# Three banks and a second copying engine in the layernorms, a reordered pipeline in the unit heads, and a retrieval that reads its operands in place

## The chip, the cores and the metric

The kernel runs on one core of one Trainium2 chip. The metric is the device time of one execution in microseconds (us). The kernel before takes 2199.98 us, the median of three runs (2199.41 to 2201.23).

A core has five engines with a queue of instructions each: TensorE (PE, matrix products; its weight loads are shown apart as PEld), VectorE (DVE), ScalarE (ACT), GpSimd (POOL) and SyncE (SP). They meet only at semaphores: an instruction waits until a counter has reached a value, and raises another when it is done. SBUF is the working memory, PSUM the memory that TensorE writes, in eight banks of 512 fp32 columns over 128 partitions.

## The reference, cut to what matters

The program is a network of eight blocks on 32 sequences of 141 tokens with 128 features: `h = h + block(_layernorm(h))`, eight times, each with another block. Two parts of it are touched, the normalization that stands before every block, and the fifth block, an attention with a decay and without softmax:

```python
def _layernorm(x, axis=-1, eps=1e-05):
    m = jnp.mean(x, axis=axis, keepdims=True)
    v = jnp.var(x, axis=axis, keepdims=True)
    return (x - m) / jnp.sqrt(v + eps)
...
v_w = basis @ v_coeffs.T
o_w = basis @ o_coeffs.T
q = _l2norm(x @ shared_q_w)          # x / max(sqrt(sum x*x), 1e-12), over the 128 features
k = _l2norm(x @ shared_k_w)
v = x @ v_w
# q, k, v: (4, 32 sequences) heads of 32 features
scores = jnp.einsum('bhqd,bhkd->bhqk', q, k)
scores = scores * decay[h] ** clip(k_pos - q_pos - 1, 0) * (k_pos > q_pos)
retrieved = jnp.einsum('bhqk,bhkd->bhqd', scores, v)
return retrieved @ o_w.T * out_scale
```

## The kernel before, in words

`h` stays in SBUF for the whole program, features on the partitions, tokens in a row (4512 columns, 141 per sequence). Each stage is one block of per-engine programs; between two stages all engines meet at a barrier, so a stage's time adds to the total directly. Everything is fp32, and each matrix product is issued as two matmul instructions.

**Layernorm** (`layernorm`, eight calls; seven treat four units, the one at 508 us a single unit). A unit is eight sequences, cut into four pairs of two (282 columns). For each pair TensorE multiplies with a centring matrix (`means`, L323, into `cent_ps`, two banks in turn). ScalarE copies every centred pair to SBUF (L373) and squares the even ones (L372); GpSimd squares the odd ones from the copy (L362). TensorE averages the squares (`variances`, L332, four pairs in four column strips of 32), ScalarE takes the root (L377), VectorE the reciprocal (L389), TensorE spreads it over the partitions (`spread`, L342, four strips of 32 rows), and VectorE multiplies (L397). TensorE's order is means(0), means(1), variances(0), means(2), spread(0), variances(1), and so on; ScalarE takes the root of a unit after the copies of the next one. A mean waits until ScalarE is through with the same bank.

**Unit heads** (`unit_heads`). For each pair GpSimd copies the tokens to a padded tile `xs`, TensorE projects to q and k (`project`, L1572) and to v (L1578), ScalarE copies q out (L1621), VectorE k (L1642) and v (L1644), GpSimd squares both (L1560), TensorE sums them (`lengths`, L1598), ScalarE takes the root (L1625), VectorE floors it and takes the reciprocal (L1655, L1657), TensorE spreads it (`spread`, L1589), and VectorE multiplies (L1651). Four sequences (two pairs) make a round, there are eight rounds, written as a hardware loop. In a round TensorE does project(u) for both pairs, then spread(u-1) for both pairs, then lengths(u); v of one pair has one PSUM tile, which VectorE has to empty before the next pair's v.

**Retrieval** (`decay_retrieval`), again a hardware loop, two sequences per turn. GpSimd copies q and k (L1727) and v (L1729) of a sequence to fixed tiles. TensorE makes the scores of two heads, then of the other two (`score`, L1741, 32 rows by 71 columns of the array each); VectorE multiplies them with the decay, two heads at a time (`weigh`, L1792). `retrieve` (L1753) makes the product with v (71 rows by 32 columns each), ScalarE copies it out (L1782), `product` (L1759) multiplies with `o_w`, VectorE adds to `h` (L1799). The score tile exists once: the next sequence's first two heads wait for weigh of this sequence's first two heads, and so with the second two.

## Time and profile before

| | us |
|---|---|
| median of 3 runs | 2199.98 |
| the profiled execution's own time | 2198.91 |
| its span | 2197.2 |
| VectorE busy in the span | 1596.0 (73%) |
| TensorE busy in the span | 1623.9 (74%) |
| ScalarE busy in the span | 1365.0 (62%) |

The span is one profiled execution, first instruction to last. The share of busy time is an average over stages that have different limits, so the parts of the change are read in their own stages: the unit heads lie at 1168 to 1249 us, the retrieval at 1249 to 1351 us, the layernorms start at 65, 317, 508, 595, 1141, 1351, 1723 and 2121 us. In a timeline row the first number is the start in us, the second the duration, and the bracket says how long the engine had been idle and who released it. A row of the use by stretch gives the stretch, its length, the busy time of PE, PEld, DVE, ACT and POOL with their instructions, then PEclk, the DMA's share and GB/s. PEclk is the share of full clock that TensorE was granted: 1.00 is 2.4 GHz, 0.50 is 1.2 GHz.

### The profile page before, as it was taken

What the parts mean: (1) busy time and instruction counts of PE and PEld (TensorE: products, weight loads), DVE (VectorE), ACT (ScalarE), POOL (GpSimd) and SP (SyncE); (2) the same over time, 40 slices, a digit from 0 to 9 for tenths busy, and PEclk for the clock granted to TensorE, in tenths of its full rate; (3) what the DMA queues carried; (4) which work ended last, traced back from release to release, by engine and by line L of the source; (5) the groups of instructions that cost most, each with busy time, mean ns of one, the idle gap of its engine ahead of it and who ended that gap; (6) DMA issues with size and microseconds to landing.
All of it is one profiled execution on the core that took longest, in us unless ns stands there. A gap on an engine that the chain in (4) does not pass through costs nothing. (4 is left out here: it accounts for less than half of the span.)

```text
span 2197.2 us, 43130 instructions
## 1 busy us (share of the span) xinstructions
PE 1623.9 (74%) x14668; PEld 1115.7 (51%) x14668; DVE 1596.0 (73%) x4082; ACT 1365.0 (62%) x3365; POOL 663.1 (30%) x1014
## 2 busy tenths in 40 slices
PE   3799997997645555655557698766666799999975
PEld 1488873444512222222224465655555478888853
DVE  5556658997589888988846554799999456666644
ACT  1258773452169999999971202399999466666640
POOL 2135544443130000000013222166666233333322
PEclk8799998997679999999998656899999799999995
DMA  5000020000000000000000000000000000000001
GB/s 151 7 9 14 14 80 32 29 20 1 1 6 1 1 1 1 1 1 1 1 1 0 0 0 0 5 10 10 10 10 9 1 1 1 1 1 2 1 1 42
DMA packets 28995, 26.44 MB, mean 12 GB/s; under 512 B 11170, under 2 KB 23120, under 8 KB 28672
## 3 DMA queue, kind: packets, MB, share of 16 engines
q1 hardware_dynamic: 27360, 22.26, 3.4%
q8 instruction: 108, 1.77, 0.3%
q0 software_dynamic: 864, 1.43, 0.3%
q14 instruction: 87, 0.71, 0.1%
q10 hardware_dynamic: 576, 0.26, 0.0%
HBM read 16.96 MB, written 2.34 MB: 9 GB/s over the span
## 5 line engine op out<-in xcount | busy, mean ns | idle before, releaser
L1397 PE MATMUL f_sum_ps<-f_value,f_cols 128*32 128x282 f32 x4096 | 271.6, 406 | 231.6 <-ACT f_value L1413 214.2
L1397 PEld LDWEIGHTS f_sum_ps<-f_value,f_cols 128*32 128x32 f32 x4096 | 121.9, 110 | 381.4 <-ACT f_value L1413 265.9
L1413 ACT ACTIVATE f_value<-f_sin_at 128x4512 f32<-128x4512 int16 x64 | 252.7, 3948 | 8.5 <-DVE f_sin_at L1452 8.5
L1413 ACT ACTIVATE f_value<-f_cos_at 128x4512 f32<-128x4512 int16 x64 | 252.6, 3947 | 0.0
L1444 DVE TENSOR_SCALAR f_angle<-normed,f_scale,f_shift 128x2256 int16<-128x2256 f32 x128 | 180.1, 1449 | 0.0
L781 PE MATMUL f_s_ps<-f_k_all,f_qbd 128*128 128x141 f32 x576 | 95.8, 304 | 92.0 <-ACT f_prob L858 88.3
L1885 POOL TENSOR_TENSOR a_prob<-a_prob,a_rinv 128x384 f32<-128x384 f32 x96 | 79.6, 829 | 245.0 <-DVE a_rinv L2054 245.0
L1360 POOL TENSOR_TENSOR h<-h,normed 128x1128 f32<-128x1128 f32 x2 | 5.1, 2574 | 490.4 <-ACT normed L1417 490.4
L2007 ACT ACTIVATE a_prob<-a_s_ps,a_negmax 128x141 f32<-128x141 f32 x288 | 105.5, 376 | 75.9 <-DVE a_negmax L2042 75.1
L781 PEld LDWEIGHTS f_s_ps<-f_k_all,f_qbd 128*128 128x128 f32 x576 | 76.9, 194 | 114.2 <-ACT f_prob L858 70.7
L1452 DVE TENSOR_SCALAR f_sin_at<-f_angle 128x4512 int16<-128x4512 int16 x64 | 85.4, 1335 | 43.0 <-ACT f_value L1413 42.7
L586 POOL TENSOR_TENSOR a_prob<-a_prob,a_rinv 128x423 f32<-128x423 f32 x96 | 85.4, 890 | 84.0 <-DVE a_rinv L671 83.9
L766 POOL TENSOR_TENSOR f_prob<-f_prob,f_left 128x423 f32<-128x423 f32 x96 | 98.9, 1030 | 36.3 <-DVE f_left L885 28.0
L2062 DVE COPY a_pt_rest<-a_rest_ps 13x128 f32<-13x128 f32 x288 | 81.2, 282 | 38.3 <-PE a_rest_ps L1943 34.2
L656 ACT ACTIVATE a_prob<-a_s_ps,a_negmax 128x141 f32<-128x141 f32 x288 | 104.3, 376 | 0.4 <-DVE a_negmax L665 0.4
L769 POOL TENSOR_TENSOR f_prob<-f_prob,f_rinv 128x423 f32<-128x423 f32 x96 | 85.4, 890 | 62.6 <-DVE f_rinv L892 62.4
L830 ACT ACTIVATE f_pt<-f_pt_ps 71x384 f32<-71x384 f32 x192 | 93.3, 486 | 15.6 <-PE f_pt_ps L791 15.6
L606 PE MATMUL a_s_ps<-a_k_all,a_qbd 128*128 128x141 f32 x576 | 94.1, 303 | 5.5 <-POOL a_vs L579 4.0
L1925 PEld LDWEIGHTS a_s_ps<-normed,a_y 128*128 128x128 f32 x576 | 79.6, 190 | 35.7 <-issue 19.2
L858 ACT ACTIVATE f_prob<-f_s_ps,f_negmax 128x141 f32<-128x141 f32 x288 | 88.3, 378 | 13.2 <-ACT f_negmax L852 9.7
L2054 DVE RECIPROCAL a_rinv<-a_rsum 128x3 f32<-128x3 f32 x96 | 16.9, 176 | 100.9 <-ACT a_prob L2007 100.9
L1925 PE MATMUL a_s_ps<-normed,a_y 128*128 128x141 f32 x576 | 88.1, 289 | 2.3 <-ACT a_prob L2007 2.3
(360 smaller groups left out, 4522.8 us busy)
## 6 DMA issues: line engine op xcount, KB each, us to landing
m_w<-in_m_w SPq DMA_DIRECT2D x16, 256.0 KB, 2.8
m_share<-expert_share SPq DMA_DIRECT2D x8, 512.0 KB, 8.9
f_qbd<-f_q_all SPq DMA_DIRECT2D x256, 8.8 KB, 1.8
a_qbd<-a_q_all SPq DMA_DIRECT2D x128, 17.6 KB, 1.9
out_h<-h SPq DMA_DIRECT2D x4, 564.0 KB, 4.9
tok_x<-in_x SPq DMA_DIRECT2D x4, 512.0 KB, 13.2
h<-in_txt POOLq DMA_DIRECT2D x1, 1232.0 KB, 12.4
w_f_we<-in_f_we SPq DMA_DIRECT2D x1, 1024.0 KB
```

Source lines behind the costliest of these rows:

```text
L586: pool.tensor_tensor(pr, pr, rinv[m % 3][:].unsqueeze(2).broadcast_to([P, TILES, SEQ]), ALU.mult).then_inc(prob_made, 1)
L606: mm = pe.matmul(scores(d)[:, t], qbd[b // 2 % 2][:, b % 2, r0:r0 + P], k_all[:, b * SEQ:(b + 1) * SEQ], start=True, stop=True)
L656: a = act.activation(prob[d % 5][:, t, 0:SEQ], scores(d)[:, t], ACT.Exp, bias=negmax[d % 3][:, t:t + 1], accum_out=rsum[d % 3][:, t:t + 1])
L766: pool.tensor_tensor(pr, pr, left[m % 3][:], ALU.mult).then_inc(mask_made, 1)
L781: mm = pe.matmul(scores(d)[:, t], qbd[b % 2][:, r0:r0 + P], k_all[:, b * SEQ:(b + 1) * SEQ], start=True, stop=True)
L830: act.activation(pt[b % 2][:, f, g * GROUP:(g + 1) * GROUP], pt_ps[n % 3][0:HALF, 0:GROUP], ACT.Copy, scale=1.0 / FLAG).then_inc(pt_sb, 1)
L858: a = act.activation(prob[d % 4][:, t, 0:SEQ], scores(d)[:, t], ACT.Exp, bias=negmax[d % 3][:, t:t + 1])
L1397: mm = pe.matmul(sum_ps[j % 2][q][32 * p:32 * (p + 1), 0:N], cols[:, j, r, cs], value[a % 3][:, i, t0:t0 + N], start=(r == 0 and cs == 1), ...
L1413: act.activation(value[a % 3][:], at[k % 2][:], ACT.Sin, bias=-math.pi, scale=STEP).then_inc(value_made, 1)
L1444: ve.tensor_scalar(angle[:, i], core.normed[:, c * T:(c + 1) * T], scale[:, n:n + 1], shift[:, n:n + 1], ALU.mult, ALU.add).then_inc(angle ...
L1925: mm = pe.matmul(scores(d)[:, t], y[b % 2][:, r0:r0 + P], x_of(b), start=True, stop=True)
L2007: a = act.activation(prob[d % 4][:, t], scores(d)[:, t], ACT.Exp, bias=negmax[d % 3][:, t:t + 1], accum_out=rsum[d % 3][:, t:t + 1])
```

## The change

Layernorm: `cent_ps` has three banks and the variance tile one; pair n lies in bank n mod 3. ScalarE squares and copies the even pairs only, VectorE copies the odd ones (for units 0 and 1 before its first reciprocal, for unit u+2 between the reciprocal and the scaling of unit u). A Sqrt of one column, whose result nobody reads, stands first on ScalarE.

Unit heads: the loops are written out. TensorE reads the tokens where they are (GpSimd copies nothing; the last column of each padded sequence is zeroed in the layernorm). ScalarE copies q and k, VectorE v. The inverses have two tiles and the squares four; spread of round u-2 stands between and behind the projections of round u, and lengths of round u-1 at the round's end.

Retrieval: the loops are written out, TensorE reads `qk_all` and `v_all` in place, and the GpSimd program is gone. Got, product and add treat two sequences at a time (282 columns), and product has a PSUM bank of its own.

```diff
         sq = [sb(f"sq{s}", [P, PAIRS, N]) for s in range(2)]
         std = [sb(f"std{u}", [P, N]) for u in range(UNITS)]
-        cent_ps = [ps(f"cent{s}", [P, 512]) for s in range(2)]
-        var_ps = [ps(f"var{s}", [P, 512]) for s in range(2)]
+        first = sb("first", [P, 1])
+        cent_ps = [ps(f"cent{s}", [P, 512]) for s in range(BANKS)]
+        var_ps = ps("var", [P, 512])
         rstd_ps = [ps(f"rstd{k}", [P, 512]) for k in range(PAIRS)]
-        mean_made, cent_made, sq_act, sq_pool, var_made, std_made, rstd_made, spread_made, normed_made = core.norm_sems
+        mean_made, cent_act, cent_ve, sq_act, sq_pool, var_made, std_made, rstd_made, spread_made, normed_made = core.norm_sems
 
         unit0 = core.norms
-        pair0 = PAIRS * unit0
+        pair0, half0 = PAIRS * unit0, PAIRS // 2 * unit0
         core.norms += UNITS
         pair = lambda u, k: PAIRS * units[u] + k
...
-                            pe.wait_ge(sq_act, 2 * unit0 + n // 2)
-                        pe.matmul(cent_ps[k % 2][:, 0:N], core.centre[:], of_pair(pair(u, k)),
+                        if n >= BANKS:
+                            pe.wait_ge((cent_act, cent_ve)[(n - BANKS) % 2], half0 + (n - BANKS) // 2 + 1)
+                        pe.matmul(cent_ps[n % BANKS][:, 0:N], core.centre[:], of_pair(pair(u, k)),
                                   start=True, stop=True).then_inc(mean_made, 1)
 
                 def variances(u):
-                    pe.wait_ge(sq_act, 2 * (unit0 + u + 1))
-                    pe.wait_ge(sq_pool, 2 * (unit0 + u + 1))
-                    if u >= 2:
-                        pe.wait_ge(std_made, unit0 + u - 1)
+                    pe.wait_ge(sq_act, half0 + 2 * (u + 1))
+                    pe.wait_ge(sq_pool, half0 + 2 * (u + 1))
+                    if u:
+                        pe.wait_ge(std_made, unit0 + u)
                     for k in range(PAIRS):
-                        mm = pe.matmul(var_ps[u % 2][k * ROWS:(k + 1) * ROWS, 0:N], core.mean_mat[:, 0:ROWS], sq[u % 2][:, k],
+                        mm = pe.matmul(var_ps[k * ROWS:(k + 1) * ROWS, 0:N], core.mean_mat[:, 0:ROWS], sq[u % 2][:, k],
                                        start=True, stop=True)
                     mm.then_inc(var_made, 1)
...
                     for k in range(1, PAIRS, 2):
...
+                    for k in range(0, PAIRS, 2):
+                        n = PAIRS * u + k
+                        act.wait_ge(mean_made, pair0 + n + 1)
+                        if u >= 2:
+                            act.wait_ge(var_made, unit0 + u - 1)
+                        act.activation(sq[u % 2][:, k], cent_ps[n % BANKS][:, 0:N], ACT.Square).then_inc(sq_act, 1)
+                        act.activation(cent[u][:, k], cent_ps[n % BANKS][:, 0:N], ACT.Copy).then_inc(cent_act, 1)
 
                 def root(u):
...
                     centre(u)
                     if u:
...
             def _(ve):
+                def centre(u):
+                    for k in range(1, PAIRS, 2):
+                        n = PAIRS * u + k
+                        ve.wait_ge(mean_made, pair0 + n + 1)
+                        ve.tensor_copy(cent[u][:, k], cent_ps[n % BANKS][:, 0:N]).then_inc(cent_ve, 1)
...
+                    ve.wait_ge(cent_act, half0 + 2 * (u + 1))
+                    ve.wait_ge(cent_ve, half0 + 2 * (u + 1))
                     for k in range(PAIRS):
                         x = cent[u][:, k].rearrange("p (b n) -> p b n", n=SEQ)
...
+                if UNITS > 1:
+                    centre(1)
                 for u in range(UNITS):
                     reciprocal(u)
-                    ve.wait_ge(cent_made, pair0 + PAIRS * (u + 1))
+                    if u + 2 < UNITS:
+                        centre(u + 2)
                     scale(u)
...
+                for n in range(2 * UNITS):
+                    pool.wait_ge(qk_sb, 2 * (n + 1))
+                    if n >= 4:
+                        pool.wait_ge(n_made, (n - 4) // 2 + 1)
+                    for m in range(2):
+                        op = pool.tensor_tensor(sq[n % 4][:, m], of_pair(m, n), of_pair(m, n), ALU.mult)
+                    op.then_inc(sq_made, 1)
...
+                def project(n):
+                    s = n % 2
+                    if n >= 2:
+                        pe.wait_ge(qk_sb, 2 * (n - 1))
+                    for m, w in enumerate(("a2_wq", "a2_wk")):
+                        mm = pe.matmul(raw_ps[s][m][:, 0:N].rearrange("p (b n) -> p b n", n=SEQ), W[w][:],
+                                       padded[:, 2 * n:2 * n + 2, 0:SEQ], start=True, stop=True)
+                    mm.then_inc(raw_made, 1)
+                    if n:
+                        pe.wait_ge(v_sb, n)
+                    for c in range(2):
+                        for f in range(2):
+                            mm = pe.matmul(v_ps[0:HALF, c, f], padded[:, 2 * n + c, f * HALF:(f + 1) * HALF], v_w[:], start=True, stop=True)
+                    mm.then_inc(v_made, 1)
+                def spread(n):
+                    pe.wait_ge(inv_made, n // 2 + 1)
+                    if n:
+                        pe.wait_ge(unit_made, n)
+                    for m in range(2):
+                        k = 2 * (n % 2) + m
+                        rows = slice(32 * k, 32 * (k + 1))
+                        mm = pe.matmul(inv_ps[m][:, 0:N], core.first_row[rows, :], inv[n // 2 % 2][rows, :], start=True, stop=True)
+                    mm.then_inc(spread_made, 1)
...
-                pe.wait_ge(x_made, SLOTS)
-                units(pe, body)
+                pe.wait_ge(ones_made, 1)
+                for u in range(UNITS + 2):
+                    for s in range(2):
+                        if is_unit(u):
+                            project(2 * u + s)
+                        if is_unit(u - 2):
+                            spread(2 * (u - 2) + s)
+                    if is_unit(u - 1):
+                        lengths(u - 1)
 
...
+                for u in range(UNITS + 1):
+                    if is_unit(u):
+                        for n in (2 * u, 2 * u + 1):
+                            act.wait_ge(raw_made, n + 1)
+                            for m in range(2):
+                                act.activation(of_pair(m, n), raw_ps[n % 2][m][:, 0:N], ACT.Copy).then_inc(qk_sb, 1)
+                    if is_unit(u - 1):
+                        act.wait_ge(n_made, u)
+                        if u >= 3:
+                            act.wait_ge(spread_made, 2 * (u - 2))
+                        act.activation(inv[(u - 1) % 2][:], n_ps[:, 0:N], ACT.Sqrt).then_inc(root_made, 1)
...
+                def leave_v(n):
+                    ve.wait_ge(v_made, n + 1)
+                    ve.tensor_copy(v_all[:, n * 4 * P:(n + 1) * 4 * P], v_ps[0:HALF].rearrange("p c f e -> p (c f e)")).then_inc(v_sb, 1)
+                def divide(n):
+                    ve.wait_ge(spread_made, n + 1)
+                    for m in range(2):
+                        op = ve.tensor_tensor(of_pair(m, n), of_pair(m, n), inv_ps[m][:, 0:N], ALU.mult)
+                    op.then_inc(unit_made, 1)
+                def inverse(u):
+                    ve.wait_ge(root_made, u + 1)
+                    ve.tensor_scalar(inv[u % 2][:], inv[u % 2][:], 1e-12, None, ALU.max).then_inc(floored, 1)
+                    ve.wait_ge(floored, u + 1)
+                    ve.reciprocal(inv[u % 2][:], inv[u % 2][:]).then_inc(inv_made, 1)
...
+                for u in range(UNITS + 2):
+                    for s in range(2):
+                        if is_unit(u):
+                            leave_v(2 * u + s)
+                        if is_unit(u - 2):
+                            divide(2 * (u - 2) + s)
+                    if is_unit(u - 1):
+                        inverse(u - 1)
                 ve.wait_ge(decay_made, 1)
...
         unit_heads(nc, core, qk_all, v_all, v_w, o_w, log_decay, decay)
 
...
+                def score(b):
                     for two in range(2):
...
                         for f in range(2):
                             for h in (2 * two, 2 * two + 1):
...
+                                k0 = b * SEQ + f * HALF
+                                mm = pe.matmul(s_ps[0:HALF, h, f * SEQ:(f + 1) * SEQ], qk_all[rows, 1, k0:k0 + HALF],
+                                               qk_all[rows, 0, b * SEQ:(b + 1) * SEQ], start=True, stop=True)
...
+                def retrieve(b):
+                    j, c = b // 2, b % 2
...
+                            v0 = (2 * b + f) * P + h * HD
+                            mm = pe.matmul(o_ps[j % 2][rows, c * SEQ:(c + 1) * SEQ], v_all[:, v0:v0 + HD], weight[b % 2][:, h, f],
+                                           start=(f == 0), stop=(f == 1))
                     mm.then_inc(got_made, 1)
...
+                def product(j):
+                    pe.wait_ge(got_sb, j + 1)
+                    if j:
+                        pe.wait_ge(h_made, j)
+                    pe.matmul(y_ps[:, 0:N], o_w[:], got[j % 2][:], start=True, stop=True).then_inc(y_made, 1)
+                score(0)
+                for b in range(BATCH):
+                    if b + 1 < BATCH:
+                        score(b + 1)
+                    retrieve(b)
+                    if b and b % 2 == 0:
+                        product(b // 2 - 1)
+                product(PAIRS - 1)
...
+                def add(j):
+                    ve.wait_ge(y_made, j + 1)
+                    h_j = core.h[:, j * N:(j + 1) * N]
+                    ve.tensor_tensor(h_j, h_j, y_ps[:, 0:N], ALU.add).then_inc(h_made, 1)
+                for b in range(BATCH):
+                    weigh(b)
+                    if b >= 3 and b % 2:
+                        add(b // 2 - 1)
+                add(PAIRS - 1)
 
 
...
+        layernorm(nc, core, "a2_ln", padded_out, gaps=padded[:, :, SEQ:])
         decay_retrieval(nc, core)
```

ScalarE, start of the first layernorm, before (`sq` square, `cent` copy, `std` root of a unit):

```order
L372 ACTIVATE a_ln_sq<-a_ln_cent_ps 128x282
L373 ACTIVATE a_ln_cent<-a_ln_cent_ps 128x282 x2
L372 ACTIVATE a_ln_sq<-a_ln_cent_ps 128x282
L373 ACTIVATE a_ln_cent<-a_ln_cent_ps 128x282 x2
L377 ACT_TABLE_LOAD
L377 ACTIVATE a_ln_std<-a_ln_var_ps,eps 128x282
L372 ACTIVATE a_ln_sq<-a_ln_cent_ps 128x282
L373 ACTIVATE a_ln_cent<-a_ln_cent_ps 128x282 x2
```

and after:

```order
L380 ACT_TABLE_LOAD
L380 ACTIVATE a_ln_first<-eps 128x1
L373 ACTIVATE a_ln_sq<-a_ln_cent_ps 128x282
L374 ACTIVATE a_ln_cent<-a_ln_cent_ps 128x282
L373 ACTIVATE a_ln_sq<-a_ln_cent_ps 128x282
L374 ACTIVATE a_ln_cent<-a_ln_cent_ps 128x282
L373 ACTIVATE a_ln_sq<-a_ln_cent_ps 128x282
L374 ACTIVATE a_ln_cent<-a_ln_cent_ps 128x282
L373 ACTIVATE a_ln_sq<-a_ln_cent_ps 128x282
L374 ACTIVATE a_ln_cent<-a_ln_cent_ps 128x282
L378 ACTIVATE a_ln_std<-a_ln_var_ps,eps 128x282
```

A unit has two squares and two copies instead of two squares and four copies, and the table load has moved from before the first root to the start.

TensorE, unit heads, one round from its first pair's v on, before (REGISTER_ALU and ISA rows work out the loop's addresses; `raw` q and k, `v`, `inv_ps` spread, `n_ps` lengths):

```order
L1578 MATMUL a2p_v_ps<-a_v_w,a2p_xs 71x128 x4
L1568 REGISTER_ALU
L1569 REGISTER_ALU
L1572 MATMUL a2p_raw_ps<-a2p_xs,w_a_wq 128x282
L1572 MATMUL a2p_raw_ps<-a2p_xs,w_a_wk 128x282
L1578 MATMUL a2p_v_ps<-a_v_w,a2p_xs 71x128 x4
L1585 ISA
L1589 MATMUL a2p_inv_ps<-a2p_inv,first_row 128x282 x2
L1585 REGISTER_ALU
L1589 MATMUL a2p_inv_ps<-a2p_inv,first_row 128x282 x2
L1594 REGISTER_ALU
L1598 MATMUL a2p_n_ps<-a2p_sq,a2p_ones 32x282 x4
```

and after:

```order
L1563 MATMUL a2p_raw_ps<-normed,w_a_wq 128x282
L1563 MATMUL a2p_raw_ps<-normed,w_a_wk 128x282
L1570 MATMUL a2p_v_ps<-a_v_w,normed 71x128 x4
L1580 MATMUL a2p_inv_ps<-a2p_inv,first_row 128x282 x2
L1563 MATMUL a2p_raw_ps<-normed,w_a_wq 128x282
L1563 MATMUL a2p_raw_ps<-normed,w_a_wk 128x282
L1570 MATMUL a2p_v_ps<-a_v_w,normed 71x128 x4
L1580 MATMUL a2p_inv_ps<-a2p_inv,first_row 128x282 x2
L1590 MATMUL a2p_n_ps<-a2p_sq,a2p_ones 32x282 x4
```

A spread of two products stands behind each projection, of the round before last; both stood behind the second projection.

TensorE in the retrieval, before (`s_ps` scores, `o_ps` from weight the retrieval, `o_ps` from got the product):

```order
L1759 MATMUL a_o_ps<-a_got,a_o_w 128x141
L1747 ISA
L1748 REGISTER_ALU
L1753 MATMUL a_o_ps<-a_weight,a_vx 32x141 x8
L1735 REGISTER_ALU
L1737 ISA
L1741 MATMUL a_s_ps<-a_qkx 71x141 x4
L1737 REGISTER_ALU
L1741 MATMUL a_s_ps<-a_qkx 71x141 x4
L1759 MATMUL a_o_ps<-a_got,a_o_w 128x141
L1747 REGISTER_ALU
L1753 MATMUL a_o_ps<-a_weight,a_vx 32x141 x8
```

and after:

```order
L1717 MATMUL a_o_ps<-a_weight,a_v_all 32x141 x8
L1704 MATMUL a_s_ps<-a_qk_all 71x141 x8
L1717 MATMUL a_o_ps<-a_weight,a_v_all 32x141 x8
L1725 MATMUL a_y_ps<-a_got,a_o_w 128x282
L1704 MATMUL a_s_ps<-a_qk_all 71x141 x8
L1717 MATMUL a_o_ps<-a_weight,a_v_all 32x141 x8
```

The product has moved behind every second retrieval, at twice the columns; the scores of a sequence are issued ahead of the retrieval of the one before, as they were.

## Rows read from the trace of the kernel before

**Rows 1.** Engine use by stretch, core 0: the unit heads, then the retrieval.

```profile
1168.30:1249.20 80.90, 57.92 (x324) 36.85 (x324) 49.06 (x86) 15.81 (x33) 26.61 (x50) 0.82 0.00 0
1249.20:1351.00 101.80, 98.10 (x1088) 61.67 (x1088) 51.46 (x96) 9.31 (x32) 25.90 (x66) 0.50 0.00 0
```

**Rows 2.** Timeline of the layernorm at 317 us: start, us, engine line operation, idle.

```profile
317.00 1.19 PE L323 MATMUL m_ln_cent_ps<-h,centre 128*128 128x282 f32 x4 [0.75 <-PEq L567]
...
318.05 0.70 ACT L373 ACTIVATE m_ln_cent<-m_ln_cent_ps 128x282 f32<-128x282 f32 x2
...
322.73 0.68 PE L332 MATMUL m_ln_var_ps<-m_ln_sq,mean_mat 128*32 128x282 f32 x8
...
323.37 1.28 ACT L377 ACT_TABLE_LOAD   x1
...
325.20 1.92 DVE L389 RECIPROCAL m_ln_std<-m_ln_std 128x282 f32<-128x282 f32 x1 [8.52 <-ACT m_ln_std L377]
...
328.06 1.52 DVE L397 TENSOR_TENSOR normed<-m_ln_cent,m_ln_rstd_ps 128x282 f32<-128x282 f32 x4 [0.95 <-PE m_ln_rstd_ps L342]
```

**Rows 3.** Engine use, four of eight layernorms, first mean matmul to first reciprocal.

```profile
65.00:74.50 9.50, 8.54 (x28) 4.50 (x28) 0.00 (x0) 5.98 (x15) 2.78 (x5) 0.76 0.00 0
...
317.00:325.20 8.20, 6.61 (x28) 3.52 (x28) 0.00 (x1) 5.81 (x15) 2.75 (x5) 1.00 0.84 276
...
508.00:515.40 7.40, 5.43 (x16) 2.49 (x16) 0.06 (x1) 4.00 (x8) 1.34 (x3) 0.50 0.00 0
...
2121.40:2129.70 8.30, 6.61 (x28) 3.56 (x28) 0.04 (x1) 5.85 (x15) 2.63 (x4) 1.00 0.00 0
```

**Rows 4.** Timeline of one round of the unit heads, from 1228.24 us.

```profile
1228.24 0.68 PE L1598 MATMUL a2p_n_ps<-a2p_sq,a2p_ones 128*32 128x282 f32 x8
...
1228.85 0.74 PE L1572 MATMUL a2p_raw_ps<-a2p_xs,w_a_wq 128*128 128x282 f32 x2
...
1229.77 1.92 DVE L1657 RECIPROCAL a2p_inv<-a2p_inv 128x282 f32<-128x282 f32 x1
```

**Rows 5.** Timeline of the rest of that round and the next reciprocal.

```profile
1230.78 0.64 PE L1572 MATMUL a2p_raw_ps<-a2p_xs,w_a_wq 128*128 128x282 f32 x2
...
1233.66 0.74 PE L1589 MATMUL a2p_inv_ps<-a2p_inv,first_row 32*128 32x282 f32 x4
...
1234.56 0.81 DVE L1651 TENSOR_TENSOR a_qk_all<-a_qk_all,a2p_inv_ps 128x282 f32 x2
...
1235.43 0.74 PE L1589 MATMUL a2p_inv_ps<-a2p_inv,first_row 32*128 32x282 f32 x4 [1.02 <-DVE a_qk_all L1651]
...
1236.10 0.68 PE L1598 MATMUL a2p_n_ps<-a2p_sq,a2p_ones 128*32 128x282 f32 x8
...
1237.63 1.92 DVE L1657 RECIPROCAL a2p_inv<-a2p_inv 128x282 f32<-128x282 f32 x1
...
1249.24 0.61 POOL L1721 MEMSET a_qkx<- 128x284 f32 x2 [14.43 <-POOLq L1542]
...
1250.66 1.25 PE L1741 MATMUL a_s_ps<-a_qkx 32*71 32x141 f32 x16 [7.54 <-POOL a_qkx L1727]
```

**Rows 6.** Timeline of the start of the unit heads, TensorE.

```profile
1170.64 1.28 PE L1572 MATMUL a2p_raw_ps<-a2p_xs,w_a_wq 128*128 128x282 f32 x2 [1.08 <-POOL a2p_xs L1552]
...
1174.36 1.15 PE L1572 MATMUL a2p_raw_ps<-a2p_xs,w_a_wq 128*128 128x282 f32 x2
```

**Rows 7.** Timeline of one batch of the retrieval, from 1258.74 us.

```profile
1258.74 1.24 PE L1741 MATMUL a_s_ps<-a_qkx 32*71 32x141 f32 x16
...
1259.91 0.84 PE L1759 MATMUL a_o_ps<-a_got,a_o_w 128*128 128x141 f32 x2
1260.00 1.39 DVE L1792 TENSOR_TENSOR a_weight<-a_s_ps,a_decay 71x564 f32<-71x564 f32 x2 [1.44 <-PE a_s_ps L1741]
...
1260.68 1.17 PE L1753 MATMUL a_o_ps<-a_weight,a_vx 71*32 71x141 f32 x16
...
1261.78 1.24 PE L1741 MATMUL a_s_ps<-a_qkx 32*71 32x141 f32 x16
```

248 lines of the change are left out of this document (47 added, 201 removed).

## The prediction, made before the changed kernel was run

> **What bounds the kernel now.** I read the use by stretch first, to see which engine and which clock each touched stage has, and then timelines, to see which wait ends last. In the layernorms nothing on TensorE or ScalarE bounds the steady part: from the first reciprocal on, VectorE goes reciprocal (1.92), a wait of 0.95 for the spread, four scalings (1.52), and the next reciprocal, 4.30 a unit (1.92 + 0.95 + 1.52, less a tenth of overlap) [rows 2]. Ahead of the first reciprocal VectorE idles 8.52 us, and this is what centring, variance, table load and root cost. In the unit heads the reader is to see a ring: lengths at 1228.24, root behind it, reciprocal at 1229.77 to 1231.69, and only then VectorE empties k and v, which TensorE's second v waits for; spread comes at 1233.66 and 1235.43, 1.77 apart because the second spread waits for VectorE's products with the first; the next reciprocal starts at 1237.63, a round of 7.86 [rows 4, 5]. In the retrieval TensorE issues without a gap: score 1.17, product 0.77, retrieve 1.10, together 3.04 a sequence [rows 7], at a granted clock of 0.50 from end to end although it is busy 98.10 of 101.80 us [rows 1].
>
> **The change, layernorm.** Take the one at 317, clock 1.00 [rows 2, 3]. Now the variance products start at +5.73 after the first mean, the table load at +6.37, the first reciprocal at +8.20. After: ScalarE starts with the load (1.28) and a one-column Sqrt (I take 0.2), so it is free at about +1.5, 0.8 later than the first mean is ready. A square and a copy take 0.70 together, as two copies do. The copy of pair 0 ends at +2.2, which lets mean 3 go; VectorE's copy (0.4 to 0.45, as ScalarE's) lets mean 4 go before that; means cost 0.48 each at this clock (two in 1.19, less 0.23 until the last is through [rows 2]). Chaining these, mean 7 starts at +4.15, the variances at +4.8, the root at +5.5 for 0.5, and the reciprocal at +6.05: 2.15 earlier. Then the period stays 4.30: VectorE's two new copies (0.31 + 0.45) lie behind the reciprocal in the 0.95 in which it waited for spread, so they cost nothing; if that cover is gone they cost 0.8 in each of two units. Where the clock rises only during the means (0.76 in the stretch at 65 [rows 3]) each of the first means costs 0.94 to 0.96, twice as much, and hides the load, and I get 1.85. Two layernorms run that stretch at 1.00, five are mixed like the first (rows 3 show both of the first kind, one of the second). The one with a single unit, at 0.50 throughout, waits for GpSimd's square of the last pair, not for the load: 0.3. Sum 2 x 2.15 + 5 x 1.85 + 0.3 = 13.8. Bounds: the load alone gone gives 7 x 1.2 = 8.4; ScalarE never waiting gives 7 x 2.6 = 18; with the copies uncovered, 13.8 - 7 x 1.6 = 2.6.
>
> The Trainium skill has a rule on this load ("ScalarE: Activation LUTs", section "What ACT_TABLE_LOAD costs"): about 1283 ns plus a drain of about 1380 ns, together 2.66 us for a switch. The trace shows the 1.28 and a root directly behind it (load to 324.65, reciprocal at 325.20 with the root between [rows 2]), so no drain appears; by the page the gain would be about 1.4 larger in each of seven, some 10 us.
>
> **The change, unit heads.** One round at clock 1.00, time 0 at the first projection. Lengths start at -0.61, the reciprocal runs +0.92 to +2.84, the first spread starts at +2.89. Up to here the parts are those of now [rows 4]. Projection 1, begun at 0, is over by 1.93 (1228.85 to the next at 1230.78 [rows 5]), 2.09 with a switch to another tile shape behind it, so TensorE idles 0.8. After it: spread 0.68 (1235.43 to 1236.10 [rows 5]), projection 2 with the switch 2.09, spread 0.68, lengths 0.61: 2.89 + 4.06 = 6.95. The 0.16 for the switch is an estimate; the spread's own step, 0.68 for about 0.47 of streaming, would make it 0.21. VectorE keeps up: emptying v at 5.8 to 6.5, products at 0.90 behind each spread start [rows 5] at 6.56 to 7.37, while the next reciprocal's turn comes at 6.95 + 0.58. So 0.91 a round less than 7.86. In time: projections start about 0.4 earlier, since no token copy on GpSimd is waited for (1.08 idle [rows 6], of which VectorE's w copies cover the rest). The first two projections cost 3.72 each at the low clock [rows 6], the next two 2 apiece, lengths(0) lies at 1180.5 and round 2 begins at 1181.1; six rounds of 6.95 bring 1222.8. In the last such round there is no projection: first spread +2.89, products to +4.60, second spread +4.65, lengths +5.33, and 1.53 on, as in rows 4, the last reciprocal: +6.86, 1229.7. From that reciprocal to the retrieval is the same work as now, 1249.24 - 1237.63 = 11.61 [rows 5], so the stage ends at 1241.3, 8.0 earlier. It would be 4 if the two drops of the clock that now make single rounds longer (0.82 mean over the stage [rows 1]) come back, and 11 if the waits between engines also shrink by the address work of the loops, which I take as nothing.
>
> **The change, retrieval.** The first score starts 1.42 behind the stage's start, after GpSimd's memsets and copies [rows 5]; now at once: 1.4. In the steady part TensorE's pieces are 1.17 for scores, 1.10 for retrieve; product of 282 columns takes 1.08 (0.47 for each of two matmuls, an estimate from rows 6, where two take 1.28 with their latency at the same clock, and 0.14 for the switch), where two of 0.77 stood. A pair of sequences: 2 x 1.17 + 2 x 1.10 + 1.08 = 5.62, against 6.08. But VectorE sets a floor: weigh starts 1.26 behind the scores and takes 1.39 [rows 7], so the second half of the next scores cannot start before 2.72 behind the first ones. Now 3.04 covers that. After, the stretch without a product is 1.17 + 1.10 = 2.27, and TensorE waits 0.45 for the second half, of which 0.43 stays: 6.05 a pair. So the regrouping saves 16 x 0.03, and 0.8 at start and end where products stood alone: 1.3. Bounds: 16 x 0.46 = 7.4 if the wait hides, and -6 if the wait falls in both halves of a pair. GpSimd's copies were hidden and are worth nothing. Retrieval: 2.7.
>
> **Sum.** 13.8 + 8.0 + 2.7 = 24.5. The profiled execution took 2198.91, 1.1 below the median; against it the changed kernel would show 2174.4, and against the median 2199.98 - 24.5 = 2175.5.
>
> **Rivals.**
>
> The clock rises in the retrieval. Rows: with the same matmuls at 98 of 101.8 us busy it stayed at 0.50 for the whole stage [rows 1], and it begins behind a stretch in which TensorE idles, as now. For: scores, retrieve and a twice as wide product stand a little closer, 3.35 us without a gap. At 1.00 the streaming part of each piece halves and a sequence is ruled by weigh's first half (0.74), a release (0.12) and half a score (0.8 to 1.2), 2.1 instead of 3.02: 30 us less, 2145. The Trainium skill ("TensorE: Matmul & The Clock Gate", section "What's actually happening") says the clock is throttled by default and activity releases it; by that, a stage this busy would already run at full clock, and rows 1 show that it does not.
>
> The layernorm gains little and the unit heads' ring stays. VectorE's copies are not covered (2.6 left of 13.8) and a round stays at 7.86 because another wait takes the old one's place, VectorE's order being the candidate: 2199.98 - 2.6 - 1 - 2.7, and at half of this 2187. I use 2188 as its middle. Against it: VectorE's work in a round is 2 x 0.67 + 2 x 0.81 + 0.31 + 1.92 = 5.2 of 6.95.
>
> Reading in place costs TensorE. Half the sequences start at an odd column of `qk_all`. If their scores streamed at half the rate, 16 x 0.94 = 15 us: 2190. Against: the old `qkx` tile gave the second half of its keys from column 71 too, without a visible difference between the halves.
>
> Slower: the clock stays low in the unit heads. The drop happens in one place, the idle of 0.8 and the strips of spread and lengths around it. A round at 0.50 is TensorE's own 2 x 3.72 + 2 x 1.3 + 1.2 = 11.2; eight of them are 34 more than 6.95 each, and the total 2209. It decides from about 24.5 / 4.25 = 6 rounds at the low clock. Against: TensorE is denser than now, when the mean is 0.82.
>
> **Chances.** Forecast 0.70, the clock rising in the retrieval 0.10, the small gain 0.10, reading in place 0.06, slower 0.04. Around the forecast the terms are uncertain by about 3 (layernorm), 3 (unit heads) and 4 (retrieval), and the stages behind shift against the clock's changes, which I allow 3: 2165 to 2186. The range takes in the small gain and part of the rise: 2158 to 2188. A measurement tells 0.2%, 4.4 us, from no change. Faster by more 0.93, within it 0.03, slower 0.04.
>
> **What would show it.** Layernorm: first mean to first reciprocal 6 to 7.6 instead of 8.2 to 9.9, reciprocals still 4.30 apart, no idle on VectorE between a reciprocal and its copies. Unit heads: reciprocals 6.95 apart. Retrieval: clock 0.50, weigh in alternating steps of 2.3 and 3.8, an idle of TensorE before every other second half. The forecast fails if the retrieval's clock rises, if VectorE's copies push the scalings, or if a round of the unit heads is longer than 7.5.

## The result, and the profile after

The changed kernel takes 2178.43 us, the median of four executions (2177.83 to 2179.76); the kernel before, run beside it, 2200.61 (2199.41 to 2201.89). The ratio is 0.990, interval 0.9883 to 0.9917: 22.2 us faster, where 24.5 were forecast. The profiled execution spans 2176.9 us against 2197.2.

Between the two traces the stages moved like this. A layernorm runs from its first mean to its last scaling, the unit heads from their first matmul to the first score, and the retrieval from there to the next layernorm.

| stage | before | after | difference | forecast |
|---|---|---|---|---|
| eight layernorms | 204.0 | 188.4 | -15.6 | -13.8 |
| unit heads, to the first score | 82.3 | 72.6 | -9.7 | -9.4 (8.0 + 1.4) |
| retrieval, from the first score | 100.6 | 102.7 | +2.1 | -1.3 |
| wide attention (L1877 and on) | 370.2 | 373.1 | +2.9 | 0 |
| all the rest, not touched | 1440.1 | 1440.1 | 0 | 0 |

Two parts came near what was worked out, one part lost where it should have gained, and one stage that nobody touched became longer. The differences of the table add up to 20.3, which is what the two traced executions differ by; the medians differ by 22.2. In the last line single stages moved by up to 1 us either way, and these shifts cancel. First the use by stretch (busy us of PE, PEld, DVE, ACT and POOL, then the granted clock, DMA share, GB/s), for the two stages that [rows 1] show of before, and for the starts of two layernorms, first mean to first reciprocal:

```profile
core 0: us, PE busy (x) PEld busy (x) DVE busy (x) ACT busy (x) POOL busy (x), PEclk, DMA share, GB/s
1158.50:1231.10 72.60, 53.42 (x324) 34.50 (x324) 43.05 (x71) 20.55 (x49) 20.35 (x32) 0.85 0.00 1
1231.10:1333.90 102.80, 100.59 (x1057) 60.83 (x1057) 51.77 (x80) 6.56 (x17) 0.04 (x1) 0.50 0.01 1
...
315.80:321.90 6.10, 5.63 (x27) 3.52 (x28) 1.81 (x5) 4.56 (x11) 2.77 (x5) 1.00 0.73 230
...
503.40:509.00 5.60, 3.09 (x16) 1.54 (x16) 0.94 (x3) 3.17 (x7) 1.44 (x3) 0.95 0.00 0
```

The last row is the single-unit layernorm, at clock 0.95 where [rows 3] have it at 0.50. The retrieval sits at clock 0.50 as before, and as forecast. The layernorm in its timeline (the rows that answer to [rows 2]):

```profile
start us, us, engine line op out<-in xcount [idle before <-releaser]
...
315.79 1.28 ACT L380 ACT_TABLE_LOAD   x1 [2.42 <-PEq L581]
...
315.83 1.67 PE L324 MATMUL m_ln_cent_ps<-h,centre 128*128 128x282 f32 x6 [0.75 <-PEq L581]
...
320.61 0.68 PE L333 MATMUL m_ln_var_ps<-m_ln_sq,mean_mat 128*32 128x282 f32 x8
...
321.36 0.50 ACT L378 ACTIVATE m_ln_std<-m_ln_var_ps,eps 128x282 f32<-128x282 f32 x1 [0.52 <-PE m_ln_var_ps L333]
321.89 1.92 DVE L397 RECIPROCAL m_ln_std<-m_ln_std 128x282 f32<-128x282 f32 x1 [0.72 <-ACT m_ln_std L378]
...
323.73 0.74 DVE L393 COPY m_ln_cent<-m_ln_cent_ps 128x282 f32<-128x282 f32 x2
...
326.13 1.91 DVE L397 RECIPROCAL m_ln_std<-m_ln_std 128x282 f32<-128x282 f32 x1
```

The reader is to see that the table load now lies beside the first means, that variances start at +4.78 and the reciprocal at +6.06 (forecast 4.8 and 6.05), and that VectorE goes from the reciprocal into its two copies without idle, the next reciprocal 4.24 later. One round of the unit heads (answers to [rows 4, 5]):

```profile
1204.03 0.68 PE L1590 MATMUL a2p_n_ps<-a2p_sq,a2p_ones 128*32 128x282 f32 x8
1204.64 0.74 PE L1563 MATMUL a2p_raw_ps<-normed,w_a_wq 128*128 128x282 f32 x2
...
1205.56 1.92 DVE L1644 RECIPROCAL a2p_inv<-a2p_inv 128x282 f32<-128x282 f32 x1
...
1207.53 0.74 PE L1580 MATMUL a2p_inv_ps<-a2p_inv,first_row 32*128 32x282 f32 x4 [0.80 <-DVE a2p_inv L1644]
1208.20 0.74 PE L1563 MATMUL a2p_raw_ps<-normed,w_a_wq 128*128 128x282 f32 x2
...
1210.22 0.74 PE L1580 MATMUL a2p_inv_ps<-a2p_inv,first_row 32*128 32x282 f32 x4
1210.90 0.68 PE L1590 MATMUL a2p_n_ps<-a2p_sq,a2p_ones 128*32 128x282 f32 x8
```

From one `lengths` to the next 6.87 (forecast 6.95), with the forecast idle of 0.80 ahead of the first spread. All gaps between reciprocals but the last are 6.87, where before they were 7.86 to 9.06. And a pair of the retrieval (answers to [rows 7]):

```profile
1242.39 1.25 PE L1704 MATMUL a_s_ps<-a_qk_all 32*71 32x141 f32 x16
...
1243.56 1.17 PE L1717 MATMUL a_o_ps<-a_weight,a_v_all 71*32 71x141 f32 x16
1243.72 1.39 DVE L1752 TENSOR_TENSOR a_weight<-a_s_ps,a_decay 71x564 f32<-71x564 f32 x2 [0.78 <-PE a_s_ps L1704]
...
1244.66 1.73 PE L1704 MATMUL a_s_ps<-a_qk_all 32*71 32x141 f32 x16
...
1246.32 1.17 PE L1717 MATMUL a_o_ps<-a_weight,a_v_all 71*32 71x141 f32 x16
...
1247.42 1.31 PE L1725 MATMUL a_y_ps<-a_got,a_o_w 128*128 128x282 f32 x2
...
1248.66 1.24 PE L1704 MATMUL a_s_ps<-a_qk_all 32*71 32x141 f32 x16
```

From start to start: scores 1.17, retrieve 1.10, scores with a wait in them 1.66, retrieve 1.10, product 1.24; together 6.27, against 6.08 before. That is the part that lost.

### The profile page after: what moved, and what is told of

It reads as the page before. It is cut to its first block and busy times, and to the rows that moved or that the text cites. A ratio compares the mean times of both kernels' runs of the same rounds, so it can differ in the third digit from the quotient of the medians.

```text
span 2176.9 us, 42006 instructions
## 1 busy us (share of the span) xinstructions
PE 1619.0 (74%) x14636; PEld 1116.0 (51%) x14636; DVE 1613.4 (74%) x4109; ACT 1349.5 (62%) x3315; POOL 630.4 (29%) x931
## 5 line engine op out<-in xcount | busy, mean ns | idle before, releaser
L1877 PEld LDWEIGHTS a_s_ps<-normed,a_y 128*128 128x128 f32 x576 | 80.5, 192 | 35.7 <-issue 19.2
L1877 PE MATMUL a_s_ps<-normed,a_y 128*128 128x141 f32 x576 | 88.9, 291 | 2.3 <-ACT a_prob L1959 2.3
```

What stands on the lines that cost most here:

```text
L1877: mm = pe.matmul(scores(d)[:, t], y[b % 2][:, r0:r0 + P], x_of(b), start=True, stop=True)
```

## Experiments on the layernorm

**The layernorm alone.** The kernel before with the new `layernorm` and nothing else.

> The kernel before with only the layernorm of the change (three banks, VectorE copies the odd pairs, the early Sqrt). By the stages of the two traces, in which the seven layernorms of four units and the one of a single unit became 15.6 us shorter, this gives 2200.6 - 15.6 = 2185.0 (2183 to 2187). By the prediction's own sum, 13.8, it gives 2186.8. Rival: part of the 15.6 is where the clock fell in one execution and not the code (the single-unit layernorm ran at 0.73 in place of 0.50 and gave 2.0 where 0.3 was worked out); then the single-unit layernorm stays at 0.50 here and gives 0.3, the others 12, 2188.

Measured: 2184.82 (2181.21 to 2187.79), ratio 0.9935, 0.9919 to 0.9952: 15.4 less than the 2200.2 beside it. That fits the stages' sum of 15.6, but the executions scatter over 6 us and the interval reaches from 10.6 to 17.8 us, so it does not tell 15.6 from 13.8. The traced execution is the fastest of the four; its layernorms sum to 187.5, 16.5 below before. The single-unit layernorm took 10.63 again, so the rival did not show here, but it does in other runs with the same layernorm code: the single unit took 11.88 in old_retrieval and 12.36 in product_split below, against 12.61 before. At 0.50 its first reciprocal comes at +7.2, at 0.95 at +5.48.

**The table load put late again.**

```diff
-                act.activation(first[:], core.eps[:], ACT.Sqrt)
```

> The changed kernel without the one-column Sqrt at the head of the layernorms, so that ScalarE loads the table ahead of the first root again. Theory: at full clock the load now delays ScalarE's first square by 0.5 (it starts 1.4 behind the first mean, which is ready at 0.8), and put late it has 0.5 of idle to lie in (the wait for the variances), so of 1.28 about 0.3 to 0.8 is paid: first mean to first reciprocal 6.3 to 6.9 in place of 6.06, seven times, 2 to 5 in all, 2180.5 to 2183.5. Most of the layernorm's gain is then the third bank and VectorE's copies. Rival: the early load is the gain (the prediction's lower bound, 1.2 in each of seven): first reciprocal 1.2 later, 8.4 in all, 2187.

Measured: 2187.98 (2187.09 to 2190.62), 9.6 slower than the changed kernel. That is near the rival's number, but its account, 1.2 in each of seven, does not hold either. Timelines of this kernel, a layernorm whose means ran mostly at 0.50, then the one that ran at 1.00 throughout:

```profile
1143.63 0.68 PE L333 MATMUL a_ln_var_ps<-a_ln_sq,mean_mat 128*32 128x282 f32 x8
...
1143.98 1.28 ACT L378 ACT_TABLE_LOAD   x1
...
1145.28 0.50 ACT L378 ACTIVATE a_ln_std<-a_ln_var_ps,eps 128x282 f32<-128x282 f32 x1
...
1145.81 1.92 DVE L396 RECIPROCAL a_ln_std<-a_ln_std 128x282 f32<-128x282 f32 x1 [1.62 <-ACT a_ln_std L378]
```

```profile
2116.08 0.68 PE L333 MATMUL f_ln_var_ps<-f_ln_sq,mean_mat 128*32 128x282 f32 x8
...
2116.32 1.28 ACT L378 ACT_TABLE_LOAD   x1
...
2118.15 1.92 DVE L396 RECIPROCAL f_ln_std<-f_ln_std 128x282 f32<-128x282 f32 x1 [1.51 <-ACT f_ln_std L378]
```

From variances to reciprocal it is 2.18 and 2.07; with the early load 1.28. So 0.8 to 0.9 is paid in each of seven behind the variances. What the early load costs differs: at 1.00 it holds up ScalarE's first square by 0.6 (variances at +4.19 without it, +4.79 with it), so the net is 0.2 (first reciprocal +6.26 against +6.06). At low clock the means are slow anyway and nothing is given back: the layernorm at 593 here, at a mean clock of 0.78 up to its reciprocal, has its variances at +5.76 and its reciprocal at +7.84, and the one at 591 in product_split below, with the early load and a clock of 0.76, at +5.77 and +7.05. I had carried the full-clock account to all seven. Of the five of mixed clock three paid 0.8 and two 0.9, so 3 x 0.8 + 2 x 0.9 + 2 x 0.2 = 4.6 is explained; the layernorms of this trace are 8.6 longer, and the rest shows as clock (the layernorm at 316 ran its first 7.9 us at 0.78, in the changed kernel at 1.00, and is 1.8 longer). That the late load is the cause of those clocks was not tested.

**VectorE's copies given back to ScalarE.** Three banks and the early load stay.

```diff
-                    for k in range(0, PAIRS, 2):
+                    for k in range(PAIRS):
...
+                        if k % 2:
+                            act.activation(cent[u][:, k], cent_ps[n % BANKS][:, 0:N], ACT.Copy).then_inc(cent_ve, 1)
+                            continue
```

> The changed kernel with the layernorm's odd pairs copied by ScalarE again; three banks and the early Sqrt stay. Theory: ScalarE then makes 0.31 + 0.30 + 0.42 for every two pairs behind the 1.4 of its late start, so the variances of the first unit wait for nothing new, but the root comes behind the copies of the second unit, about 0.5 to 1.0 later than now: first reciprocal at 6.6 to 7.1 at full clock, 3 to 6 in seven layernorms, 2181.5 to 2184.5; the spacing of the reciprocals 4.3. Rival: the third bank alone makes the gain and ScalarE has the room: 2178.4 to 2180.

Measured: 2180.93 (2179.80 to 2181.28), 2.5 slower. The trace does not bear out my account. At 1.00 the first reciprocal comes at +6.07, as with VectorE's copies, and the 2.1 that the layernorms are longer lie in the two whose clock differs: 0.95 at 315 us (0.76 in place of 1.00), 1.70 in the single unit (0.50 in place of 0.95); the others cancel. So the second copying engine is worth nothing that these runs can show, given the third bank and the early load. That the third bank carries most of the full-clock gain follows by elimination only: no run took it away by itself.

## Experiments on the retrieval

**The old retrieval in the new surroundings.** `decay_retrieval` of before, all else as changed.

> The changed kernel with the retrieval of before (copies on GpSimd, one product a sequence); layernorm and unit heads as changed. By the prediction the new retrieval was worth 2.7, so this takes 2178.4 + 2.7 = 2181.1. By the traces the stage became 0.75 longer, so this takes 2177.7. Theory: of the new retrieval 1.4 at the start is gained and 16 x 0.18 in the pairs is lost; then pairs here are 6.08 apart again, the first score comes 1.4 later, and the total is 2177 to 2178.5. Rival: the pair of 6.27 comes from reading at odd columns or from something else of the new surroundings; then the pair here is 6.08 too, which this run does not tell apart, but product_between does.

Measured: 2178.43 (2174.26 to 2179.81), the same as the changed kernel: the new retrieval as a whole is worth nothing that shows above a scatter of 5.5. In the trace the pairs are 6.08 apart again, and from the last reciprocal to the first score it takes 13.16 in place of 11.73. So the 1.4 at the start was gained, and 2.1 lost behind it; 0.7 net is what the theory gave. Against ln_alone, which has the old unit heads too, this kernel takes 6.4 less: that is the unit heads by medians, and 6.5 by their stage (80.53 to 74.07 up to the first score). Between the traces of before and after it was 8.3, of which 1.8 is that before's own unit heads took 82.29 in its profiled execution and 80.53 in ln_alone's, with the same code. Token copies, order of the spreads and ScalarE's copies were not taken apart.

**The product between the halves of a score.**

```diff
                 def score(b):
                     for two in range(2):
+                        if two and b % 2 and b >= 3:
+                            product(b // 2 - 1)
...
-                    if b and b % 2 == 0:
-                        product(b // 2 - 1)
```

> The changed kernel, with each pair's product put between the two halves of the next odd sequence's scores, where TensorE waits for VectorE in the short step or could wait. Same matmuls. Theory (a pair is 2 x 1.17 scores, 2 x 1.10 retrieve, 1.24 product and 0.49 of wait for weigh): the wait of 0.49 goes, one more switch of tile shape of at most 0.16 and a wait of about 0.1 for ScalarE's copy come, so a pair is 5.78 to 6.05 in place of 6.27, 16 x 0.22 to 0.49 = 3.5 to 8 less, 2170.5 to 2175. Rival: the wait is not in the way but the order of reads is (odd columns, bank sharing); then the pair stays at 6.2 to 6.3 and the time at 2178. Second rival: the product between the halves delays the second half of weigh, and the retrieve behind it waits for that: pair 6.6, 2184.

Measured: 2186.54 (2184.61 to 2190.04), 8.1 slower, pair 6.90. The theory had forecast a gain, and the second rival's 6.6, for a wait behind a late weigh, misses the reason too. TensorE's timeline here:

```profile
1247.54 1.21 PE L1706 MATMUL a_s_ps<-a_qk_all 32*71 32x141 f32 x8
1248.69 1.31 PE L1727 MATMUL a_y_ps<-a_got,a_o_w 128*128 128x282 f32 x2
1249.92 1.22 PE L1706 MATMUL a_s_ps<-a_qk_all 32*71 32x141 f32 x8
1251.07 1.17 PE L1719 MATMUL a_o_ps<-a_weight,a_v_all 71*32 71x141 f32 x16
1252.17 1.24 PE L1706 MATMUL a_s_ps<-a_qk_all 32*71 32x141 f32 x16
```

Eight score matmuls alone take 1.15 to the next step, and sixteen take 1.17. The eight of one half have their operands in two of four strips of 32 rows, the other eight in the other two, and the halves run beside each other when nothing parts them: in the changed kernel the second half of an unparted score (1242.39) starts 0.03 behind the first, that of a parted one (1244.66) 0.51 behind. The Trainium skill says of tiles ("TensorEngine Tiling (Array Packing)", section "Key Properties") that different ones can work in parallel; the trace agrees, with 1.15 and 1.17. So parting the halves costs a second 1.15 per pair: 6.90 is 1.15 + 1.23 + 1.15 for half, product and half, 1.17 for the other scores and 2 x 1.10 for retrieve. And the wait of the changed kernel's second half (1.66 for 1.17) is the same thing in small: while that half waits, two strips stand empty once the first half is through.

**A product of 141 columns in every step.** Copy and addition stay a pair wide; VectorE's addition moves one sequence later.

```diff
-                    pe.matmul(y_ps[:, 0:N], o_w[:], got[j % 2][:], start=True, stop=True).then_inc(y_made, 1)
+                    mm = pe.matmul(y_ps[:, cols], o_w[:], got[j % 2][:, cols], start=True, stop=True)
...
-                    if b and b % 2 == 0:
-                        product(b // 2 - 1)
+                    if b >= 2:
+                        product(b - 2)
```

> The changed kernel with the product of a pair done as two of 141 columns, one behind every retrieve (the copy and the addition stay a pair wide). In product_between a group of 8 score matmuls alone took 1.15, as long as both groups together: they lie in 2 of 4 row strips. So each wait that parts the two halves costs up to half a score, and in the changed kernel one of two scores is parted (1.66 in place of 1.17). Theory: with a product in every step no score is parted, a product takes 0.77, and a pair is 2 x (1.17 + 1.10 + 0.77) = 6.08: 16 x 0.19 = 3 less than the changed kernel, 2175.4. Rival: reading in place costs the 0.19 and not the grouping; then the pair stays at 6.27, 2178.4.

Measured: 2175.25 (2173.25 to 2177.06), 3.2 faster than the changed kernel, as the theory gave; in the traces the stage is 2.2 shorter (100.5 for 102.7). Timeline:

```profile
1255.84 1.24 PE L1704 MATMUL a_s_ps<-a_qk_all 32*71 32x141 f32 x16
1257.01 1.17 PE L1717 MATMUL a_o_ps<-a_weight,a_v_all 71*32 71x141 f32 x16
1258.11 0.84 PE L1727 MATMUL a_y_ps<-a_got,a_o_w 128*128 128x141 f32 x2
1258.88 1.24 PE L1704 MATMUL a_s_ps<-a_qk_all 32*71 32x141 f32 x16
```

The steps are 1.17, 1.10, 0.77 as before, pair 6.08. Reading in place at odd columns costs nothing that shows; it is the pair-wide product that lost 0.19 a pair.

## Experiments on the retrieval's clock

Both kernels run the retrieval at 0.50 although TensorE is busy 96% of it before and 98% after. These ask whether it has to be so. The fill is always the same matmul with an unused result (inside the retrieval it writes `y_ps` in place of `raw_ps`):

```diff
+                    pe.matmul(raw_ps[0][0][:, 0:N], W["a2_wq"][:], core.normed[:, 0:N], start=True, stop=True)
```

**12 of them behind the last spread.**

> The changed kernel with 12 more matmuls of 128 rows, 128 columns, 282 moving columns behind the last spread of the unit heads, where TensorE idles for 6.1 us ahead of the retrieval; their result is not used. Theory: the retrieval stays at clock 0.50 only because it begins there, and its own matmuls would hold 1.00 once it is reached; the fill (12 x 0.94 at 0.50 is 11.3, 5.2 more than the idle) raises the clock, and the retrieval takes about 30 less: 2178.4 - 30 + 2 to 5 = 2150 to 2154. Rival: the retrieval's tiles of 32 rows or columns do not hold the clock; it falls back to 0.50 within some us, and the kernel is 2 to 5 slower: 2180 to 2184.

Measured: median 2177.61, ratio 0.9907, from 2148.41, 2177.52, 2177.61, 2177.81 and 2183.17. In the profiled one, the 2148.41, the retrieval ran at 1.00 with pairs 4.19 apart; the others had no trace, but their mean clock over the whole kernel is 0.901 to 0.905 against 0.923. So the same code gives both: the theory's time once in five, and otherwise a time near the rival's 2180 to 2184.

**The clock held through the end of the unit heads.** 5 fills behind each of the last two `lengths`, 1 between the two spreads of each of the last two units, 14 behind the last spread.

> The changed kernel with matmuls of 128 rows, 128 columns and 282 moving columns, result not used, in TensorE's idle times at the end of the unit heads: 5 behind each of the last two groups of lengths, 1 between the spreads of each of the last two units, 14 behind the last spread. In fill_12 the profiled execution reached clock 1.00 and took 2148.4, the others 2177 to 2183 with the same code. Theory: the retrieval keeps whichever clock it is handed; here the clock does not fall at the end of the unit heads, every execution runs the retrieval at 1.00 with pairs 4.2 apart, and the time is 2178.4 - 33 - 1 = 2144 (2141 to 2149), in all rounds. Rival: the clock of the retrieval is decided by something that differs from execution to execution whatever it is handed (as the 1 of 5 in fill_12); then the rounds scatter between 2145 and 2180 here too.

Measured: 2141.50 (2139.48 to 2143.53), ratio 0.9739, 0.9722 to 0.9755: in all four. Its use by stretch, unit heads and retrieval:

```profile
1158.50:1231.50 73.00, 64.39 (x376) 43.17 (x376) 44.52 (x75) 20.55 (x49) 20.32 (x32) 0.95 0.00 1
1231.50:1300.00 68.50, 63.19 (x1056) 39.61 (x1056) 51.47 (x80) 6.51 (x16) 0.00 (x0) 1.00 0.01 2
```

The retrieval is 69.1 instead of 102.7, at 1.00, with TensorE busy 63.19 of 68.50 us where at 0.50 it was 100.59 of 102.80. That is 33.6 of the 36.9 us by which this version beats the changed kernel.

**24 fills in one piece.**

> As fill_12, with 24 matmuls in one piece behind the last spread, twice as long a full stretch ahead of the retrieval. Theory (the retrieval keeps the clock it is handed, and 12 matmuls reach the rise in some executions only): 24 reach it in all; they take 0.94 each until the clock rises and 0.48 behind it, some 14 in all against an idle of 6, and the retrieval gives back 33: 2151 to 2156 in all rounds. Rival: chance decides, as under hold; then 1 or 2 of 5 below 2160 and the others at 2185 to 2190.

Measured: 2183.68 (2182.24 to 2183.80), a little below the 2185 to 2190 that the rival gave its slow executions, and in every execution. The theory failed. The start of its retrieval:

```profile
1240.51 0.73 PE L1706 MATMUL a_s_ps<-a_qk_all 32*71 32x141 f32 x16 [0.30 <-PEq L1545]
1242.05 1.35 PE L1706 MATMUL a_s_ps<-a_qk_all 32*71 32x141 f32 x16 [0.80 <-DVE a_weight L1754]
1243.33 0.69 PE L1719 MATMUL a_o_ps<-a_weight,a_v_all 71*32 71x141 f32 x16
1243.95 1.51 PE L1706 MATMUL a_s_ps<-a_qk_all 32*71 32x141 f32 x16
1245.39 1.17 PE L1719 MATMUL a_o_ps<-a_weight,a_v_all 71*32 71x141 f32 x16
```

Retrieve takes 0.69 at first and 1.17 two steps on: the clock was there at the first score and was lost behind the two waits of 0.30 and 0.80, when the pipeline has no second sequence to work on. These waits alone do not decide it, for `hold` has the same two and kept the clock:

```profile
1231.55 0.73 PE L1714 MATMUL a_s_ps<-a_qk_all 32*71 32x141 f32 x16 [0.30 <-PEq L1545]
1233.08 1.35 PE L1714 MATMUL a_s_ps<-a_qk_all 32*71 32x141 f32 x16 [0.80 <-DVE a_weight L1762]
...
1235.91 0.69 PE L1727 MATMUL a_o_ps<-a_weight,a_v_all 71*32 71x141 f32 x16
```

**The held clock with the old retrieval.**

> As hold, but with the retrieval of before (GpSimd's copies, a product a sequence) behind the changed unit heads. Theory: the old retrieval holds the clock as well, and the two differ by their work alone. At 1.00 the pieces of TensorE halve and VectorE's weigh rules both, the old one with two additions of 141 columns a pair (2 x 0.3) where the new has one of 282 (0.45), and with the copies of GpSimd in the chain: 2144 + 1.4 + 16 x 0.15 = 2148, up to 2155 if GpSimd's copies end last. Rival: the old retrieval's matmuls, with the wait for GpSimd, do not hold the clock: 2179 again.

Measured: 2175.78 (2175.72 to 2176.58), the rival's side. TensorE at the start of its retrieval:

```profile
1231.95 0.73 PE L1742 MATMUL a_s_ps<-a_qkx 32*71 32x141 f32 x16 [1.71 <-POOL a_qkx L1728]
1233.67 1.26 PE L1742 MATMUL a_s_ps<-a_qkx 32*71 32x141 f32 x16 [0.98 <-DVE a_weight L1793]
1234.86 0.69 PE L1754 MATMUL a_o_ps<-a_weight,a_vx 71*32 71x141 f32 x16
...
1237.73 1.17 PE L1754 MATMUL a_o_ps<-a_weight,a_vx 71*32 71x141 f32 x16
```

The first retrieve takes 0.69, the second 1.17, behind waits of 1.71 for GpSimd's copy and 0.98 for the first weigh. So the new retrieval, worth nothing at 0.50, is the one that kept the clock when it was handed over. Its first wait is 0.30 where the old one's is 1.71; whether that is the reason was not tried, as no run fills the old retrieval's waits.

**The start's waits filled as well.** 3 fills behind score(0), 1 behind score(1), in `hold` and in `fill_24`.

> As hold, and 4 more such matmuls in the retrieval, where TensorE waits for the first weighs: 3 behind the first score, 1 behind the second. In hold the four timed executions took 2139.5 to 2143.5; in hold_old_retrieval and fill_24 the clock was 1.00 at the first score and fell within 4 us of it, where TensorE idles 0.8 to 1.7 between the first scores. Theory: that wait is what loses the clock, hold had margin already, and this costs the 3 matmuls less the wait, 0.5 to 1: 2141 to 2143 in every round. Rival: none of it matters and the start is as good by chance: rounds at 2175 among them.

> As fill_24 (2182 to 2184 in all four), with the same 4 matmuls in the waits of the retrieval's start. Theory: the wait between the first scores loses the clock there, so with it filled the retrieval stays at 1.00 and gives back 33 of 2183.7: 2151 to 2154. Rival: it is the 7 us of low use in the unit heads before it, or the retrieval's own matmuls, that loses the clock: 2184 to 2186 again.

Measured: hold_start 2144.89 (2140.07 to 2146.51), 3.4 slower than hold, where 0.5 to 1 was expected. In the traces the retrieval is 0.8 longer (69.9 for 69.1), and the wide attention, which neither touches, 4.4. The start of hold had margin. fill_24_start 2153.11 (2149.62 to 2153.62), 30.6 less than fill_24 for four matmuls. Behind those 24 fills it is the waits between the first scores that lose the clock: with them filled it stays for the other 60 us by the retrieval's own matmuls, without it does not. Since `hold` and the traced execution of fill_12 kept it across the same waits unfilled, what TensorE did before them decides as well; how the two add up stays open.

## Why the prediction came out, point by point

Errors of the parts cancel in the total. Against the traces, 20.3, the forecast of 24.5 is 4.2 too high: the retrieval missed by 3.5 and the wide attention by 2.9, and against them stand 1.8 more from the layernorms, nearly all of it luck with the clock, and 0.3 from the unit heads.

**Layernorm, 13.8 for 15.6.** At full clock the chain was right to 0.01 (2.15 forecast, 8.20 to 6.06). The five of mixed clock gave 9.5 (1.58, 1.69, 1.61, 1.97, 2.67) where 5 x 1.85 = 9.25 stood, a mean over single values 1.1 apart, and the two of full clock 4.06 for 4.3. The step that missed is the single unit, 0.3 for 1.99. I had priced it at 0.50 throughout; in this trace it ran at 0.95. Where it ran at 0.50 (product_split) it gained 0.25. So the 15.6 holds 1.7 of luck with the clock. The parts of the full-clock gain were shared otherwise than I had it: without the early load 8.20 already falls to 6.26, and the load adds 0.2 on top, at low clock 0.8; VectorE's copies, which I had in the chain, are worth nothing that shows. The chain's sum was right, and not its shares. That they lie in the cover of the spread wait held: the spacing fell from 4.30 to 4.24. In the kernel with the late load the root starts 1.30 behind the load's start (1143.98 to 1145.28), and the load stands without idle behind the copy ahead of it, so no drain shows on either side. By the Trainium skill ("ScalarE: Activation LUTs", section "What ACT_TABLE_LOAD costs") a switch takes 2.66 us; the trace does not agree, the 1.28 of the row is all of it.

**Unit heads, 8.0 for 8.3 (9.4 for 9.7 to the first score).** The round was 6.87 for 6.95; the assumed 0.16 for a switch of tile shape was a little high (the second projection takes 2.02 up to the spread, forecast 2.09). The drain behind the last reciprocal (11.73) gave the 1.4 that I had booked under the retrieval. Single rounds of low clock, which I had let cost up to 4, did not come. That 8.0 lies so near 8.3 is in part luck: before's own unit heads took 1.8 less in ln_alone's execution, and against that one the gain is 6.5.

**Retrieval, -2.7 forecast, +0.8 measured** (1.4 gained at the start, 2.1 lost behind). The step "product of 282 columns takes 1.08" failed: it takes 1.24. The streaming was right (the fills of fill_24 start 0.47 apart at the low clock, two of them 0.94), and the 0.14 for the switch of tile shape is the mis-sized term: it measures 0.30, for 282 columns as for 141 (0.77 less an estimated 2 x 0.235). So a pair-wide product saves 0.30 against two of 0.77 and not 0.46. The wait for the second half was 0.49 for 0.43. So 6.27 instead of 6.05, 16 x 0.22 = 3.5, the whole miss of this part. I had seen the wait, and the alternating steps of 2.27 and 3.99 (forecast 2.3 and 3.8) are there, but took it for time that TensorE merely waits, while it also parts two half scores that run beside each other. The bound of 7.4 was never to be had: hiding the wait at a halved score costs more (product_between).

**Behind the touched stages, +2.9 in the wide attention.** I had allowed 3 for shifts against the clock. In before its first 14.7 us and last 21.4 us ran at 0.74 and 0.92, after:

```profile
1730.00:1744.70 14.70, 11.97 (x72) 11.10 (x73) 2.58 (x4) 3.84 (x8) 0.52 (x5) 0.64 0.00 1
2081.70:2103.00 21.30, 16.20 (x85) 12.23 (x83) 8.79 (x27) 5.68 (x24) 3.56 (x7) 0.84 0.00 1
```

Taken from one layernorm to the next, the stage holds 11.5 us at the low clock and lasts 370.5 in before, 17.7 and 373.4 in the changed kernel, 22.2 and 374.5 in ln_alone, 10.6 and 370.0 in hold, with the same code in it; the other ten traces lie at 17.5 to 22.9 and 373.2 to 374.5. So its length goes with the time at low clock. What decides that time was not tried, so that 2.9 came so near the 3 that I had allowed is luck.

**The rivals.** The clock did not rise in the retrieval by the change alone (given 0.10). But what I called its price came near: 2.1 a sequence forecast, 2.095 in hold, and 2145 in all for 2141.5. Its make-up was another, steps of 1.62 and 2.57 in turn, so that the mean fits so well is luck. The same stage stays at 1.00 when it is entered so (in hold without a fill in its waits, behind 24 fills in one piece only with them), and at 0.50, busier, when it is not. The Trainium skill says that the default is throttled and activity releases it ("TensorE: Matmul & The Clock Gate", section "What's actually happening"). These runs agree halfway: fills ahead did raise the clock, and 100.59 busy us of 102.80 did not. Reading in place did not cost (product_split), the ring of the unit heads did go, and VectorE's copies were covered.
